# Where a mixture of experts applies its routing weights: diagonal products on TensorE, or a multiplication of each expert row on VectorE

## What was changed

A row in DRAM has 130 columns instead of 129: the routing weight travels behind the pair's index. After the bias, VectorE multiplies a tile's rows by their weights, in place. The buffer XG is therefore read by VectorE until that multiplication, and its next load waits for that. After the results have come back, VectorE adds a token's two rows in YC, and TensorE only transposes the sums. The diagonal matrices are gone.

```diff
-ROW = DM + 1
+ROW = DM + 2
...
                         if t >= 4:
                             sp.wait_ge(xt_mm, g - 3)
-                            sp.wait_ge(dst_done, g - 3)
+                            sp.wait_ge(y_done, g - 3)
                         sp.dma_start(XG[:, t % 4], rows_dram.ap()[bass.ds(row, P), :]).then_inc(rows_in[t % 4], 16)
...
                     if t >= 2:
-                        pe.wait_ge(y_done, g - 1)
+                        pe.wait_ge(y_bias, g - 1)
...
             def combine(moe, c, to):
-                pe.wait_ge(outs_in[c], 32 * (moe + 1))
-                pe.wait_ge(diag_done, 2 * (NCH * moe + c + 1))
+                pe.wait_ge(pair_sum, NCH * moe + c + 1)
                 for t in range(TILES):
-                    for k in range(2):
-                        last = mm(bank[to][:, t * P:(t + 1) * P], YC[:, k, c * TILES + t], DIAG[k][:, c * TILES + t],
-                                  start=(k == 0), stop=(k == 1))
+                    last = nc.tensor.transpose(bank[to][:, t * P:(t + 1) * P], YC[:, 0, c * TILES + t], ident)
                 last.then_inc(acc_mm, 1)
...
                 nc.vector.tensor_copy(XTOK[:, :, tt, DM:DM + 1], pair_ids[:, :, tt].unsqueeze(3))
+                nc.vector.tensor_copy(XTOK[:, :, tt, DM + 1:ROW], TOPV[:, tt, 0:2].rearrange("p t k -> p k t").unsqueeze(3))
...
+            def pair(moe, c):
+                dve.wait_ge(outs_in[c], 32 * (moe + 1))
+                tt = slice(c * TILES, (c + 1) * TILES)
+                TT(YC[:, 0, tt], YC[:, 0, tt], YC[:, 1, tt], ALU.add).then_inc(pair_sum, 1)
...
-                    TT(YO[:, t % 4], bank[4 + t % 2][:, 0:DM], MB2[:, bass.ds(expert[t] * DM, DM)], ALU.add).then_inc(y_done, 1)
+                    TT(YO[:, t % 4], bank[4 + t % 2][:, 0:DM], MB2[:, bass.ds(expert[t] * DM, DM)], ALU.add).then_inc(y_bias, 1)
+                    dve.wait_ge(y_bias, g + 1)
+                    nc.vector.tensor_scalar(YO[:, t % 4], YO[:, t % 4], XG[:, t % 4, DM + 1:ROW], None, ALU.mult).then_inc(y_done, 1)
...
-                for c in range(NCH):
-                    tt = slice(c * TILES, (c + 1) * TILES)
-                    for j in range(2):
-                        TT(DIAG[j][:, tt], across(ident, TILES), TOPV[:, tt, j:j + 1].to_broadcast([P, TILES, P]), ALU.mult).then_inc(diag_done, 1)
...
                 if moe:
                     for c in range(NCH):
-                        update(moe, c, 6 + c % 2)
+                        pair(moe, c)
+                        if c:
+                            update(moe, c - 1, 6 + (c - 1) % 2)
+                    update(moe, NCH - 1, 6 + (NCH - 1) % 2)
```

More of the change, by code:

```diff
@@ L256, in macaron_kernel @@
         TG = R.rearrange("p (d i) -> p d i", i=L)
-        DIAG = [a[:, 0:T].rearrange("p (t n) -> p t n", n=P) for a in (YA, H2)]
         MW1, MW2 = R[:, 0:NE * MH], R[:, NE * MH:2 * NE * MH]
@@ L291, in macaron_kernel @@
             "router_mm", "route_dve", "router_exp", "rank_mm", "rank_dve", "xtok_mm", "xtok_done", "rows_zero", "rows_cleared", "rows_out")]
-        map_dve, xt_mm, xt_done, w1_done, dst_done, y_done, diag_done = [sem(n) for n in (
-            "map_dve", "xt_mm", "xt_done", "w1_done", "dst_done", "y_done", "diag_done")]
+        map_dve, xt_mm, xt_done, w1_done, dst_done, y_bias, y_done, pair_sum = [sem(n) for n in (
+            "map_dve", "xt_mm", "xt_done", "w1_done", "dst_done", "y_bias", "y_done", "pair_sum")]
         rows_in, outs_out, outs_in = [[sem(f"{n}_{b}") for b in range(4)] for n in ("rows_in", "outs_out", "outs_in")]
@@ L1937, in mix_normed @@
                     norm_chunks(mix, plain, [c])
+                pair(0, 0)
+                pair(0, 1)
                 update(0, 0, 4)
+                pair(0, 2)
                 update(0, 1, 5)
+                pair(0, 3)
                 log_ratio(0)
```

## The program it belongs to

```python
xf = x.reshape(-1, EMBED_DIM)
probs = softmax(xf @ w_router)                       # 8 experts
topk_w, topk_idx = top_k(probs, 2)
weights = sum(topk_w[..., None] * one_hot(topk_idx, 8), axis=1)
h = gelu(einsum('te,ieh->tih', xf, w1) + b1)         # hidden width 512
out = einsum('tih,ihe->tie', h, w2) + b2
out = sum(out * weights[..., None], axis=1)          # only the two chosen experts count
x = x + 0.5 * out
```

## Baseline

| | |
|---|---|
| median of 3 runs | 1212.0 us (1207.89 to 1220.35) |
| profiled execution, its own time | 1209.22 us |
| its span | 1207.4 us |
| granted TensorE clock, mean | 0.932 |
| TensorE busy | 1025.3 us (85%) |
| VectorE busy | 721.1 us (60%) |
| ScalarE busy | 688.7 us (57%) |
| GpSimd busy | 525.3 us (44%) |
| chain that ended last: TensorE | 61% |
| of it line 942 (`hidden`) and line 952 (`expert_out`) | 6% and 6% |

### Profiler output for the unedited kernel

One profiled execution on the slowest core, in us unless ns is written; L12 is line 12 of the kernel. 1 busy time (PEld: TensorE's weight loads), 2 busy tenths in 40 slices (PEclk: granted clock), 3 DMA queues, 4 the chain that ended last, 5 costly groups with the idle time before them and its releaser, 6 DMA issues.

```text
span 1207.4 us, 25908 instructions
## 1 busy us (share of the span) xinstructions
PE 1025.3 (85%) x9070; PEld 633.3 (52%) x9070; DVE 721.1 (60%) x1625; ACT 688.7 (57%) x1301; POOL 525.3 (44%) x405
## 2 busy tenths in 40 slices
PE   4789999999998877899999999999629977745995
PEld 1345554555554355455555555555319964325895
DVE  0578677676775652676776776776654423555441
ACT  2576686676573652676567567665416646623561
POOL 2655545555440542545344344443344430253451
PEclk9899999999999968999999999999859989856997
DMA  9894434454443600544344344332312230011223
GB/s 347 258 314 128 103 88 103 94 129 101 89 104 68 70 1 12 127 102 115 89 107 97 82 106 107 88 90 59 156 45 59 64 110 14 18 38 47 63 68 118
DMA packets 88511, 120.02 MB, mean 99 GB/s; under 512 B 20064, under 2 KB 72032, under 8 KB 87488
## 3 DMA queue, kind: packets, MB, share of 16 engines
q1 hardware_dynamic: 81824, 96.30, 33.3%
q0 software_dynamic: 6272, 20.44, 4.6%
q10 hardware_dynamic: 288, 1.63, 0.3%
HBM read 62.66 MB, written 22.11 MB: 70 GB/s over the span
## 4 chain that ended last, share of the span: by engine, by line
PE 61%; ACT 16%; issue 9%; DVE 6%; DMA 4%; POOL 2%; SPq 1%; DVEq 0%; ACTq 0%; POOLq 0%
PE banks L942 6%; PE banks L591 6%; PE banks L952 6%; PE banks L662 5%; PE banks L676 5%; PE banks L751 3%; PE banks L620 3%; PE banks L637 3%; ACT arena L1187 3%; PE banks L669 3%; PE banks L721 2%; PE banks L726 2%; POOL moe_rows L2009 2%; DMA arena<-arena 2%; ACT arena L1197 2%
## 5 line engine op out<-in xcount | busy, mean ns | idle before, releaser
L2037 POOL TENSOR_TENSOR arena<-arena 128x1024 f32<-128x1024 f32 x64 | 151.0, 2359 | 335.1 <-DVE arena L1640 332.4
L2026 POOL TENSOR_TENSOR arena<-arena 128x1024 f32<-128x1024 f32 x64 | 150.8, 2357 | 41.8 <-ACT arena L1187 41.8
L591 PE MATMUL banks<-arena 128*128 128x512 f32 x256 | 129.8, 632 | 6.7 <-DVE arena L1559 5.9
L1179 ACT ACTIVATE arena<-banks,arena 128x512 f32<-128x512 f32 x128 | 80.6, 680 | 95.3 <-PE banks L669 95.0
L1632 DVE TENSOR_REDUCE arena<-banks 128x4 f32<-128x512 f32 x128 | 82.5, 686 | 82.1 <-PE banks L620 81.7
L2016 POOL DMA_INDIRECT moe_outs<-arena x78 | 81.7, 1047 | 103.5 <-DVE arena L1878 59.4
L1382 ACT ACTIVATE arena<-banks,arena 128x128 f32<-128x128 f32 x312 | 89.3, 370 | 61.0 <-PE banks L942 60.8
L2009 POOL DMA_INDIRECT moe_rows<-arena x64 | 63.4, 990 | 120.3 <-DVE arena L1613 101.3
L1640 DVE TENSOR_TENSOR arena<-arena 128x1024 f32<-128x1024 f32 x64 | 78.1, 1220 | 27.3 <-DMA arena<-arena 27.3
L1192 ACT ACTIVATE arena<-banks 128x1024 f32<-128x1024 f32 x64 | 65.7, 1026 | 47.2 <-PE banks L591 46.3
L952 PE MATMUL banks<-arena 128*128 x624 | 86.3, 281 | 6.4 <-ACT arena L1382 5.1
(11 more groups left out here) (221 smaller groups left out, 1942.8 us busy)
## 6 DMA issues: line engine op xcount, KB each, us to landing
arena<-arena SPq DMA_DIRECT2D x256, 128.0 KB, 3.7
arena<-rstd SPq DMA_DIRECT2D x128, 256.0 KB, 4.2
moe_rows<-arena POOLq DMA_DIRECT2D x12, 903.0 KB, 6.5
arena<-moe_rows SPq DMA_DIRECT2D x78, 64.5 KB
arena<-in_rot SPq DMA_DIRECT2D x4, 1024.0 KB, 11.4
arena<-in_mw SPq DMA_DIRECT2D x2, 2048.0 KB, 11.1
arena<-moe_outs SPq DMA_DIRECT2D x16, 256.0 KB, 4.9
arena<-ssm_a SPq DMA_DIRECT2D x4, 512.0 KB, 5.8
```

The source lines that it names most:

```text
L591: mm(bank[k], w_qkv[d][:, w0:w0 + P], src, start=True, stop=True).then_inc(proj, 1)
L2026: nc.gpsimd.tensor_tensor(TA[:, n % 2], RAW, ROTV[:, :, 0, c * C:(c + 1) * C], ALU.mult).then_inc(cos_done, 1)
L2037: nc.gpsimd.tensor_tensor(TA[:, n % 2], TA[:, n % 2], TB, ALU.add).then_inc(rot_sum, 1)
```

## Measured

The edit cost 19.0% of the run time.

The kernel became slower by a fifth: 1442.2 us (median of 10 runs, 1435.8 to 1451.8) against 1211.8 us (10 runs), a ratio of 1.190 with a 95% interval of 1.185 to 1.195. The forecast was 1378 us with a range up to 1430, so the direction came true and the size did not.

The account below looks back on a forecast made before the run. The prediction took TensorE to bound the kernel, with a ring through the row load closing within one tile: 1212 + 147 (ring) + 24 (low clock) - 5 (shorter final sums) = 1378 us, range 1345 to 1430.

Parts of the forecast that it names:

- the ring: Expert loop: each row load waits for the multiplication four tiles back; 3.99 us a tile instead of 1.89, 147 us in all.
- The other way out that it named: Rival: loads land before TensorE's transposes, loop stays 1.89 us, 1207 us in all; within 1% 0.03, faster 0.02.
- the term of 1.16 us: Expert loop: from the transposition's start (line 934) to the second product's end (line 952), 1.16 us a tile.
- the low clock: Tile loops: granted clock 0.77 as between the mixtures, 1.16 us becomes 1.5, adding about 24 us.
- TensorE idle for half of the time: Tile loops: TensorE idles half of the time while the ring waits, which lowers the granted clock to 0.77.
- the load with its hand-over: In the ring: a row load from issue to landing, 1.77 us a tile.
- the bias addition and multiplication with their hand-overs: In the ring: 0.16 us to the bias, 0.29 for it, at most 0.29 for the multiplication, two hand-overs at 0.16.
- the saving at the end: Final sums: 64 products shrink to 16 transposes behind additions; 5 us off of 10.06.

## Afterwards

### Why the prediction was right about the ring and wrong about its size

The main cause is the wait of the row loads. The multiplication reads the routing weight from the row buffer, so the buffer comes free only after it, and the next load into it starts too late. With that wait alone put into the kernel before, and nothing else of the change, the time was 1418.4 us against 1212.1; with eight row buffers in the changed kernel instead of four it was 1211.0. The prediction had named this: it said that the ring of second product, bias, multiplication, load, transposition and next second product closes within one tile whatever the four buffers, and that the load, hidden before, would stand in every tile. That was right, and so was the direction. The other way out that it named, loads that land in time after all, did not come about: TensorE waited for a load at 35 of 39 tiles of a loop, where it had waited twice, for 0.5 us in all, in the first loop of the kernel before.

The extra pass of VectorE is no cause of its own. It takes 0.29 us a tile, and with eight buffers the loops with it took 160.0 us, against 158.8 before. Inside the ring it costs its share: the run with the wait alone, which lacks the multiplication, was 24 us faster than the changed kernel, 0.34 us for each of 70 tiles, with a granted clock that was a little higher too (0.78 and 0.75 in its loops).

The step that failed is the term of 1.16 us from the start of the transposition to the end of the second product, which the prediction took from the steady loop of the kernel before and stretched to 1.5 for a low clock. In the changed kernel it is 2.1 us in a tile whose second product runs at a full clock (1090.63 to 1092.73 in the chain of waits, the product 1.17 of it) and 2.9 where the clock is low (1007.89 to 1010.83, the product 2.08). What was missing in both is TensorE's read of the expert's number, which says where the matrix of the second product lies. It stands in TensorE's program between the two, and the prediction put it at nothing. The trace of the kernel before does show it, among the rows of TensorE's sequencer for weight loads (PEldq). Here are the first and the last step of the read, for one tile before, then for one after (durations in ns as shortest/median/longest, then the first and last start in us):

```profile
L947 PEldq TENSOR_LOAD <-arena x1: 309/309/309, 1122.7 to 1122.7; - x1
...
L947 PEldq SEQ_ASSERT  x1: 18/18/18, 1123.2 to 1123.2; - x1
...
L946 PEldq TENSOR_LOAD <-arena x1: 310/310/310, 1002.7 to 1002.7; - x1
...
L946 PEldq SEQ_ASSERT  x1: 18/18/18, 1003.3 to 1003.3; - x1
```

Before, it was over while earlier matmuls still ran (a first product, 1122.71 to 1123.77), and the second product started 0.11 us behind the transposition (1123.61 and 1123.72). In a ring that waits for each load TensorE has nothing left to run: the read starts with the transposition (1002.72), the second product has to wait for it (1003.60), and it is paid in full, 0.4 to 0.6 us a tile. With the read moved ahead of the transposition, so that it falls into the wait for the load, the gap is gone and the changed kernel took 1381.4 us instead of 1442.2.

The loss of 230 us splits like this, each part the difference between two runs, in this order of steps:

| part of the loss | forecast | measured |
|---|---|---|
| the ring at a full clock without the read, less what the change saves | 147 - 5 = 142 | 1360.3 - 1212.9 = 147 |
| the read of the expert's number | 0 | 1410.5 - 1360.3 = 50 |
| the low clock | 24 | 1442.2 - 1410.5 = 32 |

To price the low clock, eight products that nothing reads were put into the wait of each tile; the granted clock in the loops then was 1.00 instead of 0.71 and 0.67, and the time 1410.5 us. With the read moved ahead as well it was 1360.3. In another order the parts differ: the read moved alone, without added products, gave 61 us, since the clock rose to 0.79 with it.

That the clock would fall was right, and its price a little small, 24 us against 32: the prediction took 0.77, from the stretch between the mixtures, and the loops had 0.71 and 0.67. It also had TensorE idle for half of the time; at that clock it was busy for two thirds of it (128.3 of 195.2 us in the first loop). The Trainium skill says on the page "TensorE: Matmul & The Clock Gate", section "HAM oscillation — how this bites in real kernels", that in a loop of short groups of matmuls, each shorter than the wait for a DMA behind it, the clock can fall back to the lower of its two levels (1.2 and 2.4 GHz) at each group. The trace agrees in part: with the waits the loops had 0.71 and 0.67, and with eight row buffers, without the waits, 1.00; but no wait for a load was longer than 2.4 us here, and the clock was not low in every tile, as the eight matmuls of the second product took 1.17 us in one and 2.08 in another.

The first line of the table came out near its forecast by luck, since errors partly cancel. In the run with the eight added products and the read moved, the ring is 4.37 us in one tile (1002.29 to 1006.66) and 4.31 on average over the 70, and not 3.99. In that tile the load with its hand-over is 2.0 instead of 1.77, transposition and second product 1.38 instead of 1.16, and the bias addition and multiplication with their hand-overs 0.98 instead of 1.06. On average that is 22 us too little over 70 tiles. But the ring replaced not 1.89 us a tile, which holds for the undisturbed tiles of the kernel before, but 2.09 on average (79.4 us between the first and the last of 39 bias additions); that is 14 us too much. With the saving at the end, about 3 us smaller than taken, these would turn the forecast's 142 us into 153, where 147 was measured; what the 6 us between are, no run shows. On the load, the Trainium skill, page "DMA: Bandwidth & Descriptors", section "Anatomy of one DMA — SWDGE (gpsimd) path", gives about 2.0 us of fixed cost for a transfer issued by GpSimd, whatever its size, most of it the receipt of the write. The trace agrees in size: the 128 rows that GpSimd scatters took a median of 2.3 us from issue to landing in the changed kernel. The loads of the ring have another issuer, SyncE; they took 1.6 to 2.4 us for about 66 KB in the chains of waits.

The saving at the end was taken as 5 us of the 10.06 of the final products (what the prediction calls 64 products are 32, each of which shows as two matmuls). The two traces show 2.4: from the first load of results to the last update 14.6 us before and 12.2 after, in which VectorE now waits for each quarter of the results to land (it adds pairs at 1436.60, 1438.87, 1440.63 and 1442.24). In the time with eight buffers it cannot be seen.

### What to carry to other kernels

When a value moves into a buffer, look at who reads it last: the buffer's reload now waits for that reader, and if the reader stands behind work that the reloaded data must pass on the same in-order engine, the number of buffers counts only as far as it exceeds the distance in that engine's program. Count that distance in tiles: here four buffers less the three tiles by which TensorE transposes ahead of its second product left one, and eight buffers opened the ring again. A duration taken from a loop that runs ahead holds only there; for a ring add every instruction that the engine's own sequencer must do between two links, even if the chain of waits of the loop before shows no time for it: the rows of the sequencer do.

### What the runs showed of the hardware that was not expected

- Reading one number from memory into a register of TensorE's sequencer costs about 0.6 us between two matmuls when the engine is starved (0.62 us in the run with eight added products, at a full clock) and shows as "issue" in the chain of waits. In the loop before, it ran under earlier matmuls, and 0.11 us lay between the starts of the same two groups. Moved ahead of the wait for the load, it took 50 us off over 70 tiles.
- Adding matmuls that nobody needs made the kernel faster: 16 more matmuls in each of 70 waits took 32 us off (1442.2 to 1410.5), since the granted clock in the loops went from about 0.69 to 1.00. A product of 128x128 in f32 shows as two matmuls of 0.11 us each; with 26 of them a tile they filled the wait and set the pace.
